# The mask of preceding edges: from VectorE's product to a sum on TensorE and a Relu on ScalarE

**Profiler page.** One profiled execution on the slowest core, in us unless ns is written; L12 is line 12 of the kernel. 1 busy time (PEld: TensorE's weight loads), 2 busy tenths in 40 slices (PEclk: granted clock), 3 DMA queues, 4 the chain that ended last, 5 costly groups with the idle time before them and its releaser, 6 DMA issues.

```text
span 4385.8 us, 87474 instructions
## 1 busy us (share of the span) xinstructions
PE 2956.9 (67%) x18710; PEld 2189.1 (50%) x18710; DVE 2990.5 (68%) x12042; ACT 1416.7 (32%) x4649; POOL 3106.0 (71%) x3144
## 2 busy tenths in 40 slices
PE   5677667776666666666666677777777777677554
PEld 3455446654444444444444466666655555466443
DVE  7577559974444555545444589988888888589664
ACT  3333332233333333333333333333343333322133
POOL 5777777777777777777777777777677777777500
PEclk9987558855555555555555588877767787578677
DMA  7899873311111111111111233333313332143232
GB/s 294 315 379 372 326 261 113 113 25 26 25 26 26 25 26 26 26 25 26 25 25 26 65 112 100 102 110 99 99 53 90 87 96 83 42 119 118 71 98 69
DMA packets 410044, 454.47 MB, mean 104 GB/s; under 512 B 65002, under 2 KB 381460, under 8 KB 409620
## 3 DMA queue, kind: packets, MB, share of 16 engines
q1 hardware_dynamic: 309876, 401.37, 27.9%
q0 software_dynamic: 100000, 51.40, 4.8%
HBM read 221.50 MB, written 231.02 MB: 103 GB/s over the span
## 4 chain that ended last, share of the span: by engine, by line
POOL 43%; issue 21%; DVE 19%; DMA 7%; PE 6%; POOLq 2%; DVEq 1%; SPq 1%; ACT 1%; ACTq 0%
POOL sorted_rows L441 43%; DVE peak_ps L801 5%; DVE raised L784 3%; DMA sorted_rows<-edges,position 3%; DVE picked L725 3%; PE misc_ps L528 2%; DMA edges<-in_edge_attr 2%; DVE lent L717 2%; DMA win<-sorted_rows 1%; POOLq L441 1%; DVE hot_owner L708 1%; PE start_ps L497 1%; DVE raised L812 1%; DVE peak_ps L779 1%; DVE rank_c L735 1%
## 5 line engine op out<-in xcount | busy, mean ns | idle before, releaser
L441 POOL DMA_INDIRECT sorted_rows<-edges,position x3125 | 3083.6, 987 | 1022.3 <-issue 949.5
L501 PE MATMUL place_ps<-start_sb,lent 98*128 98x128 bf16 x3125 | 875.6, 280 | 1033.3 <-DVE rank_f L725 1031.3
L612 ACT ACTIVATE start_sb<-start_ps 98x128 bf16<-98x128 f32 x3125 | 865.7, 277 | 1663.9 <-PE start_ps L497 804.6
L497 PE MATMUL start_ps<-hot_owner,hot_block 128*98 128x128 bf16 x3125 | 977.9, 313 | 144.5 <-ACT start_sb L612 105.6
L725 DVE CUSTOM_DVE_ANT_0 picked<-place_ps,hot_owner 128x128 bf16<-128x128 f32 x3125 | 886.9, 284 | 99.9 <-issue 62.9
L501 PEld LDWEIGHTS place_ps<-start_sb,lent 98*128 98x128 bf16 x3125 | 375.2, 120 | 1149.7 <-DVE rank_f L725 1116.5
L503 PE MATMUL place_ps<-hot_owner,lent 128*128 128x128 bf16 x3125 | 892.6, 286 | 0.0
L740 DVE SCALAR_TENSOR_TENSOR position<-rank_c,src_f 128x5 int32<-128x5 f32 x625 | 104.6, 167 | 1079.0 <-DMA sorted_rows<-edges,position 1031.1
L497 PEld LDWEIGHTS start_ps<-hot_owner,hot_block 128*98 128x98 bf16 x3125 | 460.3, 147 | 621.3 <-ACT start_sb L612 611.1
L474 PE MATMUL same_ps<-lent 98*128 98x128 bf16 x3125 | 651.5, 287 | 78.0 <-DVE lent L717 38.0
L528 PE MATMUL misc_ps<-win,ident_f 128*128 128x224 f32 x2548 | 701.2, 438 | 0.0
(11 more groups left out here) (79 smaller groups left out, 1413.4 us busy)
## 6 DMA issues: line engine op xcount, KB each, us to landing
sorted_rows<-zeros SPq DMA_DIRECT2D x110, 1568.0 KB, 26.2
win<-sorted_rows SPq DMA_DIRECT2D x56, 1344.0 KB
edges<-in_edge_attr SPq DMA_DIRECT2D x625, 80.0 KB
sorted_rows<-edges,position POOLq DMA_INDIRECT x3125
win<-sorted_rows SPq DMA_DIRECT2D x28, 1008.0 KB
win<-sorted_rows SPq DMA_DIRECT2D x14, 1680.0 KB
win<-sorted_rows SPq DMA_DIRECT2D x14, 1568.0 KB
win<-sorted_rows SPq DMA_DIRECT2D x14, 896.0 KB
```

Of the source, the lines that this page charges most:

```text
L441: nc.gpsimd.indirect_dma_start(out=rows[:, :], out_offset=bass.IndirectOffsetOnAxis(ap=position[:, t:t + 1], axis=0), in_=edges[:, k, j * ...
L497: nc.tensor.matmul(start_ps[0:BLOCKS, 0:P], hot_block[:, t, :], hot_owner[:, t, :], start=False, stop=False, skip_group_check=True).then_i ...
L501: nc.tensor.matmul(place_slot(j), hot_block_t[:, slot, j * P:(j + 1) * P], start_sb[:, j, :], start=True, stop=False)
L612: nc.scalar.activation(start_sb[:, j, :], start_ps[0:BLOCKS, 0:P], ACT.Copy)\
```

**Old kernel.**

- median of 3 runs: 4397.47 us (4393.61 to 4400.94)
- the profiled execution's own time: 4387.55 us
- span in that profile: 4385.8 us
- POOL busy: 3106.0 us, 71% of the span
- DVE busy: 2990.5 us, 68%
- PE busy: 2956.9 us, 67%
- ACT busy: 1416.7 us, 32%
- chain that ended last, by engine: POOL 43%, issue 21%, DVE 19%, DMA 7%, PE 6%

**Reference program.**

```
row = src
seg_sum  = segment_sum(edge_attr, row)
seg_max  = where(cnt > 0, segment_max(edge_attr, row), 0)
seg_mean = seg_sum / max(cnt, 1)
h   = relu(concat([seg_sum, seg_max, seg_mean, u]) @ W1 + b1)
out = x + (h @ W2 + b2)
```

**Modification.** The triangle is now 0 where the column's edge comes later than the row's and -1 elsewhere (`later_b`, in place of `before_b`). PE writes it into a whole part of `same_ps` with one product of the identity by the triangle, repeated for each tile of the part (a moving operand of 512 columns for part 0 and of 128 for part 1), and then adds the pair products on top. So `same_ps` holds 1 only where the block is the same and the row's edge comes earlier, and 0 or -1 elsewhere. `mark_earlier` moves from DVE to ACT and is a Relu from PSUM to the same bf16 tile, one for each part, after the copies of tiles 0 and 1 of the running table. The waits between the engines are the same by name: `same_ready` for the mark, `earlier_ready` for the next writer of the bank and for `place_tile`.

```diff
             nc.gpsimd.memset(zeros[:, :], 0.0).then_inc(const_made, 1)
-            nc.gpsimd.memset(before_f[:, :], 1.0).then_inc(const_made, 1)
+            nc.gpsimd.memset(later_f[:, :], 0.0).then_inc(const_made, 1)
...
-            nc.gpsimd.affine_select(out=before_f[:, :], in_=before_f[:, :], compare_op=ALU.is_gt, fill=0.0,
+            nc.gpsimd.affine_select(out=later_f[:, :], in_=later_f[:, :], compare_op=ALU.is_gt, fill=-1.0,
                                     base=0, pattern=[[1, P]], channel_multiplier=-1).then_inc(const_made, 1)
...
@@ match_tile (tensor)
                     hot = hot_block_t[:, slot, j * P:(j + 1) * P]
-                    last = nc.tensor.matmul(same_ps[:, j * P:(j + 1) * P], hot, hot, start=True, stop=True)
+                    if j in (0, BANK_TILES):
+                        a, z = ((0, BANK_TILES), (BANK_TILES, GROUP))[j // BANK_TILES]
+                        nc.tensor.matmul(same_ps[:, a * P:z * P].rearrange("p (j m) -> p j m", m=P), ident_b[:, :],
+                                         later_b[:, :].unsqueeze(1).to_broadcast([P, z - a, P]), start=True, stop=False,
+                                         skip_group_check=True)
+                    last = nc.tensor.matmul(same_ps[:, j * P:(j + 1) * P], hot, hot, start=False,
+                                            stop=j in (BANK_TILES - 1, GROUP - 1), skip_group_check=True)
...
@@ scalar
+                def mark_earlier(m, slot, part):
+                    a, z = ((0, BANK_TILES), (BANK_TILES, GROUP))[part]
+                    act.wait_ge(same_ready, m * 2 + (part + 1))
+                    nc.scalar.activation(earlier[:, slot, a * P:z * P], same_ps[:, a * P:z * P], ACT.Relu)\
+                        .then_inc(earlier_ready, 1)
...
                     for j in range(GROUP):
                         if has(n, LAG_PLACE):
                             copy_start(group - LAG_PLACE, j, placed_segment(n, s), j == 0 and opens(n), n == LAG_PLACE)
+                        if j in (0, 1) and has(n, LAG_EARLIER):
+                            mark_earlier(group - LAG_EARLIER, (g - LAG_EARLIER) % GROUPS, j)
...
@@ vector
-                def mark_earlier(m, slot, part):
-                    a, z = ((0, BANK_TILES), (BANK_TILES, GROUP))[part]
-                    dve.wait_ge(same_ready, m * 2 + (part + 1))
-                    nc.vector.tensor_tensor(earlier[:, slot, a * P:z * P].rearrange("p (j m) -> p j m", j=z - a),
-                                            same_ps[:, a * P:z * P].rearrange("p (j m) -> p j m", j=z - a),
-                                            before_b[:, :].unsqueeze(1).to_broadcast([P, z - a, P]), ALU.mult)\
-                        .then_inc(earlier_ready, 1)
...
                         if has(n, LAG_PLACE):
                             pick_rank(group - LAG_PLACE, (g - LAG_PLACE) % GROUPS, j)
-                        if j in (0, 1) and has(n, LAG_EARLIER):
-                            mark_earlier(group - LAG_EARLIER, (g - LAG_EARLIER) % GROUPS, j)
```

More of the change, by code:

```diff
@@ L106, in build @@
         iota_f = sb("iota_f", [P, RANKS], FP32)
-        before_f = sb("before_f", [P, P], FP32)
-        before_b = sb("before_b", [P, P], BF16)
+        later_f = sb("later_f", [P, P], FP32)
+        later_b = sb("later_b", [P, P], BF16)
         ident_f = sb("ident_f", [P, P], FP32)
@@ L680, in _ @@
             nc.vector.tensor_copy(iota_f[:, :], iota_i[:, 0:RANKS]).then_inc(const_cast, 1)
-            nc.vector.tensor_copy(before_b[:, :], before_f[:, :]).then_inc(const_cast, 1)
+            nc.vector.tensor_copy(later_b[:, :], later_f[:, :]).then_inc(const_cast, 1)
             nc.vector.tensor_copy(ident_b[:, :], ident_f[:, :]).then_inc(const_cast, 1)
```

**After the run.** Change in run time: -0.95%.

The changed kernel takes 4354.36 us (median of 4 runs, 4347.83 to 4364.25) against 4396.31 us of the kernel before on the same chip: a ratio of 0.9905, 95% interval 0.9881 to 0.9930, so 42 us less. The sign was predicted, and the time lies in the range; the size does not fit: 18 us were forecast.

The account below looks back on a forecast made before the run. POOL's own pace, 1.286 us a send, bounds unpaired stretches; in paired chunks DVE and PE bind each other. At -0.51 us a chunk, 35 chunks sum to -18 us from the median 4397.47: 4380 us, range 4348 to 4406.

Parts of the forecast that it names:

- The bound of POOL's waits: Whole run: POOL waits 69 us in all, the most a faster ranking can give; 48 us in the named stretches.
- Steps in which DVE waits for PE gain nothing: Paired chunks, 2.1 steps each: PE's added columns hide at the full clock, 0, and cost +0.3 us at the half.
- at the half clock nothing is gained: Paired steps in which PE waited for DVE, half clock: between -0.80 and +0.08 us, taken as +0.08.
- a chunk gains 0.51 us of the 4.0 that leave DVE: Paired chunks: -0.76 us from steps where PE waits and +0.25 from the others, -0.51 us a chunk.
- Relieving one meets the other soon: Late third reduction: DVE and PE are bound to each other, so relieving one soon meets the other; no size given.
- The middle of 0.17 and 0.80 in a step where PE waits: Paired steps in which PE waited for DVE, full clock: gain between 0.17 and 0.80 us, taken as -0.49.
- The pair product's earlier start: Same steps, full clock: pair product 0.30 us after the transpose, before 0.47, so PE's next tile comes 0.17 earlier.
- ACT hides both marks: ACT's two Relus a step: overrun at most 0.1 to 0.2 us in one paired step of five, taken as zero.
- 512 columns take 0.24 or 0.44 us on PE: The triangle product of part 0 on PE: 0.24 us at the full clock, 0.44 at the half.
- The rival in which PE's clock rises: Paired chunks: PE's added columns raise its clock, plane sums run faster, POOL's waits go: -48 us, 4349; chance 0.17.
- PE's list takes DVE's place: Rival, paired chunks: PE's longer list replaces DVE's as the bound, no change: +2 us, 4399; chance 0.28.
- Start and tail 0: Before POOL's first send, which follows the zero fill, and after its last: no change, 0 us.

Follow-up runs that it names:

- the run in five pieces: The changed kernel with DVE's one 128x640 owner comparison split into five of 128x128 against a column of scalars: 4385.9 us, ratio 0.9987.
- the runs with narrowed features: The kernel before with DVE's raise and maxima cut to 29, 26 or 20 of 32 features: 4351.9, 4344.6 and 4344.4 us.
- the second profile: Profile of the changed kernel run once more without any edit: median 4353.1 us, ratio 0.9914 to the kernel before.
- the run with the idle triangle: The kernel before with the triangle products written on PE and overwritten by the pair products, the mark staying on DVE: 4424.7 us, ratio 1.0084.
- the run with the triangle twice: The changed kernel with the triangle added twice a step, 640 more columns on PE: 4385.6 us, ratio 0.9997.

**Why the prediction had the sign and missed the size.**

- *The bound of POOL's waits* (69 us at most, 48 in the named stretches): right. 47 us were there, and 45 of them went.
- *Steps in which DVE waits for PE gain nothing, and at the half clock nothing is gained; so a chunk gains 0.51 us of the 4.0 that leave DVE*: this is the step that failed. From 3030 to 3190 a chunk gained 35.7 - 32.5 = 3.2 us, and DVE's list alone gave 0.9 us for 1.0 freed, with the clock at 0.81. The rows had it: DVE waited 3.0 us of 170 for PE, 2%. I counted its five waits as one step a chunk that PE rules, where their length said that PE never rules a step for long. Over the longer stretch 2860 to 3190, DVE's waits for PE before and after:

```profile
DVE picked L725 <- issue: 9.4, 3, 3.3
DVE picked L725 <- PE place_ps L503: 4.8, 9, 0.7
```

```profile
DVE picked L733 <- PE place_ps L509: 30.6, 74, 3.3
```

  4.8 us of 330 turn to 30.6. "Relieving one meets the other soon" was right, but not as soon: PE took over only when POOL was nearly at its own pace. These 30.6 us are not free for more work on DVE, as the run in five pieces shows. (The three pauses before, without a releaser, are gone after; the runs with narrowed features keep theirs, 9.5 us with 29, and lose POOL's waits without that.)
- *The middle of 0.17 and 0.80 in a step where PE waits*: 3.2 us over the five steps of a chunk are 0.64 a step, and they end at POOL's pace, so the upper end was the nearer one. The pair product's earlier start, the lower end, was not what ruled.
- *ACT hides both marks*: right. The Relus took 0.595 and 0.272 us, against 0.58 to 0.68 and 0.28 foreseen, and the 2 us of waits that are left bound what they cost:

```profile
L626 ACT ACTIVATE lent<-same_ps 128x512 bf16<-128x512 f32 x625 | 372.0, 595 | 0.2
L626 ACT ACTIVATE lent<-same_ps 128x128 bf16<-128x128 f32 x625 | 169.7, 272 | 0.1
```

- *512 columns take 0.24 or 0.44 us on PE*: right, by the start of the product behind it, at the full clock (0.22) and at the half (0.43):

```profile
3037.74 0.38 PE L476 MATMUL same_ps<-later_b,ident_b 128*128 128x512 bf16 x1
3037.96 0.22 PE L479 MATMUL same_ps<-lent 98*128 98x128 bf16 x1
...
1305.65 0.63 PE L476 MATMUL same_ps<-later_b,ident_b 128*128 128x512 bf16 x1
1306.08 0.31 PE L479 MATMUL same_ps<-lent 98*128 98x128 bf16 x1
```

- *The rival in which PE's clock rises* gave 4349 us, close to the result, and the clock did rise, to 0.85. That the time lies in the range is owed to this rival, whose case set the lower end. But its cause is not the cause: the waits go at 0.81 too, with nothing added on PE, and at 0.87 with more added they come back. Why the clock rose here and not with the same columns on the kernel before (0.80) stays open.
- *PE's list takes DVE's place*: wrong for one triangle, with which POOL keeps its pace, true from the second on (22 us of waits).
- *Start and tail 0*: the profile shows 2 and 10 us. The start varies without the change: the runs with narrowed features send first at 55.1 to 56.8. The 10 us are a matter of the clock at the end; by the second profile 3 of them would be left.
- *Not in the sum*: that sends get longer, 10 us here.

**What to carry to other kernels.**

Of two engines that wait for each other, the one whose waits are short in sum was the bound here, however many there were: weigh waits by their length against the stretch, and give what is taken off that engine its full worth until the next pace (here POOL's) is met. The pace that it meets is the bound on the gain; both were in the rows before. Added work on the other engine cost only what it overran: one triangle was covered by DVE's shorter list, two were not. Afterwards DVE had little left to spend, though it then waited for PE: before work is put back, look for waits on the last stage (here for POOL's slots).

**What the runs showed of the hardware.**

A send of POOL gets longer when it begins while DVE runs a comparison, or a first maximum, that reads SBUF alone. In the run with the idle triangle, once in each unpaired chunk (32.4 us instead of 32.1):

```profile
1314.06 0.48 DVE L712 TENSOR_TENSOR hot_owner<-owner,iota_b 128x640 bf16<-128x640 bf16 x1
1314.12 1.27 POOL L441 DMA_INDIRECT sorted_rows<-edges,position  x1 [0.31 <-issue]
```

and in the run with the triangle twice:

```profile
1318.95 0.48 DVE L727 TENSOR_TENSOR hot_owner<-owner,iota_b 128x640 bf16<-128x640 bf16 x1
1319.18 1.10 POOL L441 DMA_INDIRECT sorted_rows<-edges,position  x1 [0.30 <-issue]
```

The comparison had 0.42 and 0.25 us to go, and the send took 0.29 and 0.12 us more than 0.98: what is left of the comparison less 0.13. Over 2700 to 3200 of the profile after, 52 sends begin within a comparison for the one-hot rows or within the first maximum of a plane group, and that holds for 48 of them (0.26 to go, 0.13 more; 0.36, 0.24; 0.41, 0.28; under 0.13, nothing). The other four begin in its first 0.04 us and lose nothing; then the comparison is the one that gets longer, 0.54 us here in place of 0.49:

```profile
2804.18 0.54 DVE L724 TENSOR_TENSOR hot_owner<-owner,iota_b 128x640 bf16<-128x640 bf16 x1
2804.20 0.98 POOL L441 DMA_INDIRECT sorted_rows<-edges,position  x1 [0.30 <-issue]
```

In the same stretch of before, the 24 sends that begin within a mark of 512 columns and the 65 within a pick, which read one operand from PSUM, stay at 0.98. The Trainium skill ("SBUF — State Buffer", section "SBUF: two separate sides") gives a reason: DVE and GpSimd share a pair of ports, which whichever starts first holds for its whole instruction, DVE where it has two inputs in SBUF (against an operation of GpSimd that reads SBUF) or runs in a mode that takes both ports. The traces agree in part: the send waits for the comparison, but a send does not hold a comparison up for its own whole length, since the 524 owner comparisons that begin while a send runs in the profile after keep their 0.49 us (the longest 0.52). Two tensors are not needed either: in the run in five pieces, whose pieces have one tensor each, 51 sends that begin within a piece are longer by 0.03 to 0.08 us (0.20 to go, 0.07 more). A piece takes only 0.25 us, and that run has the shortest sends.

Since DVE's steps follow POOL's sends, the overlap can repeat chunk after chunk, as in the run with the idle triangle; moving any of DVE's work, as this change does, shifts it. That is how an idle product on PE cost 18 us in sends: 0.28 us in each of the 49 chunks from 900 to 2500 are 14 of them.

PE's clock at the very end, in the same network, differs between executions of the same kernel: 14 products take 3.09 us in the last steps of one profile of the changed kernel and 1.67 in the other, which is worth 7 us of the span (57.5 and 50.5), and 10 against the network on the full clock throughout (47.5).
